# Perceiver kernel, attention stage: sum of probabilities gathered over four units instead of two

**Profile.** One profiled execution on the slowest core, in us unless ns is written; L12 is line 12 of the kernel. 1 busy time (PEld: TensorE's weight loads), 2 busy tenths in 40 slices (PEclk: granted clock), 3 DMA queues, 4 the chain that ended last, 5 costly groups with the idle time before them and its releaser, 6 DMA issues. The chain is left out here.

```text
span 807.2 us, 13855 instructions
## 1 busy us (share of the span) xinstructions
PE 697.6 (86%) x5299; PEld 533.8 (66%) x5299; DVE 504.4 (62%) x906; ACT 372.8 (46%) x695; POOL 287.1 (36%) x230
## 2 busy tenths in 40 slices
PE   4784799987989969999699887979979879999997
PEld 2673477754767646667455454559955679999986
DVE  4866567765667666677657764233872356776774
ACT  2464255654545655456545543513751424444441
POOL 1474158664665844586634632320000100000000
PEclk9997599998999999999989988997999899999999
DMA  9434622214322225222057433103610403345400
GB/s 244 123 134 166 149 65 60 65 50 89 78 60 51 47 63 127 53 53 65 20 130 188 112 69 118 40 17 117 185 35 1 116 2 109 108 134 157 137 5 27
DMA packets 49086, 71.97 MB, mean 89 GB/s; under 512 B 18414, under 2 KB 30110, under 8 KB 48894
## 3 DMA queue, kind: packets, MB, share of 16 engines
q1 hardware_dynamic: 43710, 64.81, 30.5%
q10 hardware_dynamic: 5312, 6.29, 2.9%
HBM read 40.79 MB, written 5.00 MB: 57 GB/s over the span
## 5 line engine op out<-in xcount | busy, mean ns | idle before, releaser
L520 POOL TENSOR_TENSOR probs_room<-probs_room 128x512 f32<-128x512 f32 x128 | 167.1, 1322 | 198.9 <-PE ps_o L1103 182.2
L619 ACT ACTIVATE probs_room<-ps_e 128x512 f32<-128x512 f32 x256 | 148.6, 599 | 160.3 <-PE ps_e L1083 158.4
L721 DVE TENSOR_REDUCE row_max<-ps_m 128x1 f32<-128x512 f32 (+1 forms) x256 | 168.9, 682 | 83.7 <-PE ps_m L1054 82.2
L1054 PE MATMUL ps_m<-k_stack,q_group 96*128 96x512 f32 (+1 forms) x256 | 116.6, 468 | 22.3 <-DVE row_max L721 12.4
L1083 PE MATMUL ps_e<-q_group,k_stack 99*128 99x256 f32 x512 | 116.0, 310 | 12.7 <-DVE q_group L735 10.2
L1083 PEld LDWEIGHTS ps_e<-q_group,k_stack 99*128 99x128 f32 x512 | 92.7, 198 | 45.7 <-issue 15.5
L491 POOL TENSOR_TENSOR k_rstd<-k_var,minus_half 128x16 f32<-128x16 f32 x32 | 94.4, 2949 | 2.5
L1054 PEld LDWEIGHTS ps_m<-k_stack,q_group 96*128 96x128 f32 x256 | 50.4, 202 | 55.9 <-issue 27.5
L1103 PE MATMUL ps_o<-probs_room,ones_hd 128*32 128x256 f32 x512 | 52.8, 401 | 2.5 <-POOL probs_room L520 2.5
L1093 PE MATMUL ps_o<-probs_room,v 128*32 128x256 f32 x512 | 40.6, 408 | 0.0
L1093 PE MATMUL ps_o<-probs_room,v_new 128*32 128x256 f32 x512 | 40.5, 410 | 0.0
(11 more groups left out here) (351 smaller groups left out, 1433.7 us busy)
## 6 DMA issues: line engine op xcount, KB each, us to landing
k_stack<-k_T_hi SPq DMA_DIRECT2D x128, 128.0 KB, 2.4
k_stack<-k_T_lo SPq DMA_DIRECT2D x64, 128.0 KB, 2.4
down_rows<-L_ffn_down_proj_w SPq DMA_DIRECT2D x8, 704.0 KB
v<-ctx SPq DMA_DIRECT2D x8, 512.0 KB, 5.2
gate_rows<-L_ffn_gate_proj_w SPq DMA_DIRECT2D x8, 512.0 KB, 4.0
up_rows<-L_ffn_up_proj_w SPq DMA_DIRECT2D x8, 512.0 KB, 5.1
x<-L_attn_W_in ACTq DMA_DIRECT2D x14, 256.0 KB, 2.9
w_scratch<-k_stack SPq DMA_DIRECT2D x1, 2048.0 KB, 7.7
```

Of the source, the lines that this page charges most:

```text
L520: pool.tensor_tensor(prs[:, pair % 2, :], probs(n * UN + 2 * j), probs(n * UN + 2 * j + 1), ALU.add).then_inc(s["pair_ready"], 1)
L619: act.activation(probs(i), ps_e[u % 2][:], ACT.Exp).then_inc(s["p_ready"], 1)
L721: dve.reduce_max(mx[:, t, kb:kb + 1], ps_m[u % 2][:, 0:keys_in(kb)], AX.X).then_inc(s["mx_ready"], 1)
L1054: pe.matmul(ps_m[u % 2][:, 0:m], qg[0:3 * HD, h, t * P:(t + 1) * P], kst[h % 2][0:3 * HD, kb * BK:kb * BK + m], start=True, stop=True).the ...
```

**Starting point.**

| | us |
|---|---|
| median of three runs | 809.13 (808.16 to 811.84) |
| the profiled execution's own time | 808.91 |
| its span in the profile | 807.2 |
| TensorE busy | 697.6 (86% of the span) |
| VectorE busy | 504.4 |
| ScalarE busy | 372.8 |
| GpSimd busy | 287.1 |
| of this, additions of probabilities (L520), 128 of 1322 ns | 167.1 |
| of this, powers (L491), 32 of 2949 ns | 94.4 |
| TensorE sums (L1103), 512 instructions | 52.8 |

**Task.**

```python
def _attn(q, k, v):
    s = jnp.einsum('bhqd,bhkd->bhqk', q, k) * SCALE
    p = jax.nn.softmax(s, axis=-1)
    return jnp.einsum('bhqk,bhkd->bhqd', p, v)
# 16 heads of width 32, 256 queries, 4096 context rows less 16 (the last 16 go through a second,
# small attention, "dca", whose result is added)
q = _ln((x @ Wq + bq).reshape(b, s1, H, HD), qn_w, qn_b)
k = _ln(kv[..., :HD], kn_w, kn_b)
ctx = _attn(qT, k.transpose(0, 2, 1, 3), v.transpose(0, 2, 1, 3))
```

**Patch.** GpSimd adds four units into one tile, with three additions instead of one for each two units: the first writes the tile (units 0 and 1 of the four), the second and third add one unit in place. The two tiles of `prs` stay, each now standing for four units. TensorE sums two tiles at a time, fours 0 and 1 of a head in the batch after unit 13, fours 2 and 3 at unit 5 of the next head; the batches after units 1, 5 and 9 hold no sums. ScalarE's wait before it writes a buffer of probabilities again is for the addition that read that unit. `key_scale` and the small attention's GpSimd work keep the units before which they are issued. Left out below is only the renaming of the semaphore `pair_ready` to `added`.

```diff
--- before.py
+++ after.py
...
@@ -319,6 +319,10 @@
         def stack(sp, h, c):
             stack_high(sp, h, c)
             stack_low(sp, h, c)
+
+        def added(i):
+
+            return i // 4 * 3 + max(i % 4, 1)
 
         def probs(i):
 
@@ -507,17 +511,23 @@
 
             for n in range(NG * G):
                 g, h = divmod(n, G)
-                for j in range(UN // 2):
-
-                    pair = n * UN // 2 + j
-                    for t in (h * UN + 2 * j, h * UN + 2 * j + 1):
+                for u in range(1, UN):
+                    i = n * UN + u
+                    for t in ((h * UN, h * UN + 1) if u == 1 else (h * UN + u,)):
                         if g + 1 < NG and block_at(t, 3) is not None:
                             key_scale(g + 1, block_at(t, 3))
-                    if g == NG - 1:
-                        dca_pool(h * UN + 2 * j)
-                    pool.wait_ge(s["p_ready"], n * UN + 2 * j + 2)
-                    wait(pool, "sum_ready", pair - 1)
-                    pool.tensor_tensor(prs[:, pair % 2, :], probs(n * UN + 2 * j), probs(n * UN + 2 * j + 1), ALU.add).then_inc(s["pair_ready"], 1)
+                        if g == NG - 1 and t % 2 == 0:
+                            dca_pool(t)
+                    if u % 4 == 0:
+                        continue
+                    four = prs[:, i // 4 % 2, :]
+                    pool.wait_ge(s["p_ready"], i + 1)
+                    if u % 4 == 1:
+                        wait(pool, "sum_ready", i // 4 - 1)
+                        pool.tensor_tensor(four, probs(i - 1), probs(i), ALU.add).then_inc(s["added"], 1)
+                    else:
+                        pool.wait_ge(s["added"], added(i - 1))
+                        pool.tensor_tensor(four, four, probs(i), ALU.add).then_inc(s["added"], 1)
 
         @block.scalar
         def _(act):
@@ -550,7 +560,7 @@
 
             def out_parts(n, h):
 
-                act.wait_ge(s["sum_ready"], (n + 1) * UN // 2)
+                act.wait_ge(s["sum_ready"], (n + 1) * UN // 4)
                 wait(act, "f_ready", n)
                 act.activation(o[:], ps_o[h % 2][:], ACT.Copy).then_inc(s["o_ready"], 1)
 
@@ -615,7 +625,8 @@
                         i = n * UN + u
                         act.wait_ge(s["es_ready"], i + 1)
                         wait(act, "pv_ready", i - PR + 1)
-                        wait(act, "pair_ready", (i - PR) // 2 + 1)
+                        if i >= PR:
+                            act.wait_ge(s["added"], added(i - PR))
                         act.activation(probs(i), ps_e[u % 2][:], ACT.Exp).then_inc(s["p_ready"], 1)
                         if n and u == 6:
                             out_parts(n - 1, (h - 1) % G)
@@ -1094,15 +1105,16 @@
                                      start=u < 2, stop=u >= UN - 2, skip_group_check=True)
                 last.then_inc(s["pv_ready"], 1)
 
-            def sums(n, h, j):
-
-                pair = n * UN // 2 + j
-                pe.wait_ge(s["pair_ready"], pair + 1)
-                for t in range(2):
-                    row = (2 * j + t) % 4 * HD
-                    last = pe.matmul(ps_o[h % 2][row:row + HD, LQ:], ones[:], prs[:, pair % 2, t * LQ:(t + 1) * LQ], start=False, stop=j >= UN // 2 - 2,
-                                     skip_group_check=True)
-                last.then_inc(s["sum_ready"], 1)
+            def sums(n, h, two):
+
+                for q in (2 * two, 2 * two + 1):
+                    four = n * UN // 4 + q
+                    pe.wait_ge(s["added"], (four + 1) * 3)
+                    for t in range(2):
+                        row = (2 * q + t) % 4 * HD
+                        last = pe.matmul(ps_o[h % 2][row:row + HD, LQ:], ones[:], prs[:, four % 2, t * LQ:(t + 1) * LQ], start=False, stop=two == 1,
+                                         skip_group_check=True)
+                    last.then_inc(s["sum_ready"], 1)
 
             def batch(n, j):
 
@@ -1111,9 +1123,8 @@
                     wait(pe, "og_ready", n - 1)
                 for u in range(4 * j, 4 * j + 4):
                     weighted(g, n, h, u)
-                if j:
-                    sums(n, h, 2 * j - 1)
-                sums(n, h, 2 * j)
+                if j == 2:
+                    sums(n, h, 0)
 
             def fold(n, h):
 
@@ -1144,7 +1155,7 @@
                         if u == 14 and ahead:
                             turn_max(n + 1)
                         if u == 5 and n:
-                            sums(n - 1, (h - 1) % G, UN // 2 - 1)
+                            sums(n - 1, (h - 1) % G, 1)
                         if u == 1 and n:
                             batch(n - 1, 3)
                         elif u % 4 == 1 and u > 1:
@@ -1193,7 +1204,7 @@
             batch(NG * G - 1, 3)
             pe.wait_ge(s["p_ready"], NG * G * UN)
             keep_busy(pe, keep, ps_e[0], 4)
-            sums(NG * G - 1, G - 1, UN // 2 - 1)
+            sums(NG * G - 1, G - 1, 1)
             keep_busy(pe, keep, ps_e[0], 2)
             fold(NG * G - 1, G - 1)
             keep_busy(pe, keep, ps_e[0], 12)
```

More of the change, by code:

```diff
@@ L242, in attend @@
                  "ktf_ready ktlo_ready ms_ready mx_ready nm_ready mp_hi mp_ready mt_ps qm_ready es_ready p_ready pv_ready "
-                 "wT_ps wh_ready wl_ready pair_ready sum_ready o_ready f_ready og_ready rden_ready cx_ready")
+                 "wT_ps wh_ready wl_ready added sum_ready o_ready f_ready og_ready rden_ready cx_ready")
         s = {n: p.sem(n) for n in names.split()}
```

**Predicted.** TensorE was taken to set the pace in the heads' loop. Three groups gaining 7 us and a last group gaining 6.4 less about 3 us summed to 10 us less, 799 us, range 789 to 811.

**Effect.** New time over old: 1.019, so slower.

The changed kernel takes 826.95 us, median of four runs (818.59 to 828.31), against 808.79 us (808.16 to 811.84) for the kernel before: ratio 1.019, 95% interval 1.015 to 1.023. It is slower by 18 us; 799 us was forecast. It leaves out the one slow execution in each of three later runs (834.36, 807.84 and 838.58 us), which their medians and ranges include. The profiled execution took 827.04 us, its span is 825.3 us, and the mean granted clock fell from 0.942 to 0.918.

The account below looks back on a forecast made before the run.

Parts of the forecast that it names:

- three sets of sums fewer save 1.6 us a head: TensorE, heads' loop: five sum sets a head become two, each 0.54 us; 26 us for 16 heads if nothing else binds.
- GpSimd would end the last key block's power at 294.4 us: GpSimd after unit 13's sums: six additions and two scales, 14.1 us from 280.34, end at 294.4 instead of 292.5.
- the first three groups would gain 7 us: First three groups of heads: each saves 6.4 us, less 2.5 and 1.5 us for late scales, 7 us together.
- the price of lateness: TensorE, first three groups: last key block's wait grows about 2.5 us a group; other blocks' late scales allowed 1.5 us.
- the last group would gain 3.4 us: Last group of heads: 6.4 us saved, less about 3 us at its end, where last sums wait for six additions.
- has no such scales: Last group: no key-block scales standing behind late additions, so no deduction for them from its 6.4 us.
- The way in which the forecast could fail: Three groups' half heads with two scales: late scales and additions hold VectorE, TensorE, exponentials; costs 14 us, 813 us; slower 0.16.

**Why the prediction was wrong.**

The main cause of the 18 us is the late release of the tile that GpSimd begins at unit 9. With sums taken in pairs, its buffer is free only after the sums at unit 13, so three additions start about four units late and hold those behind them. This was isolated: with each four of units summed by itself, after units 9, 13, 1 and 5, the kernel took 797.7 us, 0.981 of the kernel before (0.975 to 0.987); with that release alone put back, by one wait of GpSimd and no other edit, it took 835.0 us, 1.031 (1.027 to 1.035). Putting both late releases back gave 1.025 (1.019 to 1.031), so the one at unit 5 adds nothing that shows. GpSimd's added work is not the cause: the kernel at 0.981 has all of it.

How a late tile becomes lost time, link by link:

- GpSimd works in order. The addition of unit 9 stands still, and with it the additions and powers behind it. Counted from the start of the sums after unit 13, the power for the last key block ended after 15.8 us, 12.7 us before the change, and 10.7 us where each four is summed by itself.
- ScalarE has six buffers for exponentials. The exponential of unit 14 needs the buffer of unit 8, whose addition is the one that is held. ScalarE waited 65.4 us for additions between 150 and 460 us; before, and with each four summed by itself, that wait does not appear.
- TensorE waits behind both. Its waits from 100 to 560 us, leaving out those after the heads' loop, sum to 66.5 us, against 50.6 before. In the last group seven of them (row maxima, scores, a transposed weight row, the small attention, the last sums) sum to 18.6 us, against 8.7 before.
- TensorE's granted clock falls to half in or after its longer waits: it was 0.63 from 509 to 537 us, a stretch that follows a wait of 5.90 us and holds one of 3.32 us. Between 90 and 540 us the granted clock, taken by stretches of 110, 110, 110 and 120 us, was 0.91, 0.97, 0.95, 0.94 before and 0.88, 0.94, 0.94, 0.83 after. With levels of 1.2 and 2.4 GHz, a stretch lies at the lower one for twice the share that is missing to 1.00 (120 x 2 x 0.17 = 41 us in the last stretch after): 52 us in all before and 94 us after.

"TensorE: Matmul & The Clock Gate" of the Trainium skill, section "HAM oscillation — how this bites in real kernels", charges time spent throttled at (1 - 1.2/2.4), that is half. By that rule 42 us more at half clock would cost up to 21 us, an estimate. The run with filled waits, told next, bears the rule out only as an upper bound: by the same working from its stretches (0.94, 0.98, 0.97, 0.97) it had 31 us at half clock, 62 us less than the changed kernel, which would be worth up to 31 us, and it was 14 us faster.

How much the clock carries was tried: with TensorE kept at work by products with the identity ahead of its longest waits, and the late additions left as they are, the changed kernel took 812.9 us, 1.003 of the kernel before (1.000 to 1.006), at a granted clock of 0.962. Its stretch from 509 to 537 us, at 0.63 in the changed kernel, ran at 1.00. This points to the clock as a large part of the changed kernel's loss. The 14 us don't measure that part exactly, as the fillers also cover waits that the kernel before has (3.75 us a group) and lift the clock above the 0.942 of that kernel. Nor is the clock's part the same in each kernel. In the traced pair that isolates the late release, 795.3 and 825.1 us, the granted clock was 0.940 and 0.937, and TensorE's waits grew from 45.0 to 66.8 us: there most of what the release costs is the waits themselves. The other executions of the later kernel of that pair took 834.8 to 837.1 us at 0.915 to 0.927, so the clock can add some 10 us to the same program. What is shown is that the late release costs the time; how it divides between waits and clock is shown only roughly.

The steps of the prediction, one by one:

- That three sets of sums fewer save 1.6 us a head, 0.54 us each, was somewhat high: from the first fold to the second (the fold is one small product a head), a stretch with no wait above 1 us in either kernel, it took 161.27 - 132.31 = 29.0 us before and 160.93 - 133.24 = 27.7 us after, 1.3 us less. A set of two matmuls does cost what a set of four costs, 0.54 us in both. "TensorE: Matmul & The Clock Gate", section "Measured speedup vs the span model", of the Trainium skill has matmuls on different tiles of the array overlap at a few nanoseconds each; the two 0.54 us agree.
- That GpSimd would end the last key block's power at 294.4 us, from six additions and two scales behind the sums of unit 13, came out to the tenth, by luck in the last digit. The order of the work was right; but the sums were done about 1 us earlier than assumed (the first addition starts at 279.38, not 280.34), and the additions and scales took 15.1 us in place of 14.1.
- That the first three groups would gain 7 us was wrong: over the ten intervals from the fold of head 0 to that of head 10 they lost 2.0 us (281.6 to 283.5). The step that failed is the price of lateness, 2.5 us a group for a longer wait for the last key block and 1.5 us for other blocks. The wait for the last block did not grow, it shrank from 3.75 to 2.69 us, and a wait of 2.28 us for the block before it came up. All waits of TensorE from 90 to 420 us grew by 4.7 us (37.5 to 42.2), less than the 12 us allowed. What the prediction put at nothing is the clock behind the waits: from 90 to 420 us TensorE was at half clock for 15 us more than before, an estimated cost of up to 8 us. From 292 to 308 us the granted clock was 0.68 in the changed kernel, and behind the wait of 2.28 us a batch of products took 1.92 instead of 1.07 us. The 13 us that ten heads save went on the two together.
- That the last group would gain 3.4 us because it "has no such scales" was the largest miss: the part from the fold of head 10 to that of head 15, which holds it, lost 16.9 us, 118.8 to 135.7. The prediction allowed 3 us for waits there, for the last sums alone; that wait grew by 1.7 us, and the other six of the seven waits above by 8.1 us, with the granted clock at 0.83 from 420 to 540 us against 0.94. The group has a power of its own, the small attention's, and that attention's other steps and the issue of weight loads follow the held exponentials in program order. Moving this one power ahead of the additions gave 825.0 us, 2 us less, within the runs' spread; the held exponentials remained. How the rest of the 16.9 us divides among those steps was not tried.
- The way in which the forecast could fail was named, late scales holding VectorE and late additions holding exponentials, but it was priced at 14 us without the clock, and given a chance of 0.16. The time on that side should have been worked out for every consumer that waits for an addition, ScalarE's buffer reuse first.

The late release is not the only way to lose. With the pairs of sums moved to units 9 and 3, so that the tiles came free early, the kernel still took 826.1 us: TensorE then waited 19.9 us for tiles that GpSimd had not finished. With two tiles, a pair of sums asks for both to be full at once, and is either late in releasing or early in asking. In these runs the gain came only where one tile was summed while the other was filled; merged pairs with more than two tiles were not tried.

**What to carry to other kernels.**

When a double buffer is consumed in pairs, ask at which step each half comes free and list everything that stands behind its producer in program order, and every other engine whose buffers the producer releases. A kernel that feeds TensorE closely should be priced with the clock: here 28 us at a granted clock of 0.63, 21 us of them at half clock, came with waits of 5.90 and 3.32 us. I estimate that this cost up to 10 us on top of the waits, as a batch of products takes 1.92 us at half clock and 1.07 us at full. Four sums, each taken alone as soon as its tile is full, beat two merged pairs by 29 us, although TensorE does twice the sets.

**What the runs showed of the hardware that was not expected.**

- In the changed kernel the clock fell to half in a wait of 5.9 us, was full again for less than 4 us, fell again in a wait of 3.3 us, and from there to 536 us was full only once more for less than 4 us, though TensorE was busy 22.08 of the 28 us from 509 to 537. In the kernel before, with waits of 3.2 and 2.35 us at the same instructions, the clock was at half twice for under 4 us, and then stayed full. In these two traces the cost of a wait is not in proportion to its length.
- Idle time filled with useless products was worth 14 us: the changed kernel went from 827.0 to 812.9 us, at a granted clock of 0.962 against 0.918; the kernel before has 0.942.
